# Layer 1's pass of a graph network: types DMA, key counts and pair copies of a step in another order on ScalarE

**Trace summary.** The page is one execution under the profiler, slowest core; times in us unless marked ns, Lnnn a source line. Parts: engine busy times, 40 slices in busy tenths (PEclk is TensorE's granted clock), DMA queues, the critical chain, the costliest instruction groups (busy, mean ns, idle before and its releaser), DMA issues. The chain is left out here.

```text
span 11589.5 us, 202068 instructions
## 1 busy us (share of the span) xinstructions
PE 5869.2 (51%) x47058; PEld 4839.9 (42%) x47058; DVE 5329.5 (46%) x22698; ACT 2279.7 (20%) x7270; POOL 8338.2 (72%) x7621
## 2 busy tenths in 40 slices
PE   3444444743333333676137777777754444444441
PEld 2333333532222223566137767767743333333331
DVE  6666666555555555777112222232253333333335
ACT  1111111424445445100000020020032222222221
POOL 6777777256666665677777757757758888888886
PEclk9999999955555555777569878988955555555555
DMA  3222223253333333566124434434445555555554
GB/s 101 79 79 79 79 79 79 104 88 84 87 85 87 85 87 73 150 166 172 30 71 142 137 114 142 139 113 138 128 107 95 103 101 96 103 97 99 103 95 109
DMA packets 1070096, 1188.56 MB, mean 103 GB/s; under 512 B 625432, under 2 KB 891230, under 8 KB 1044446
## 3 DMA queue, kind: packets, MB, share of 16 engines
q1 hardware_dynamic: 561744, 951.16, 25.1%
q0 software_dynamic: 415232, 165.05, 13.8%
q10 hardware_dynamic: 93040, 71.51, 2.5%
HBM read 991.93 MB, written 195.09 MB: 102 GB/s over the span
## 5 line engine op out<-in xcount | busy, mean ns | idle before, releaser
L472 POOL DMA_INDIRECT gathered_p<-table_l,index_p x3136 | 3057.4, 975 | 1174.8 <-issue 927.8
L1989 POOL DMA_INDIRECT sum<-summed_p,row_index_p x1568 | 2465.8, 1573 | 525.1 <-issue 464.1
L512 PE MATMUL chunk_sum_p<-onehot_p,gathered_p 128*48 128x128 f32 x6272 | 1509.3, 422 | 1910.9 <-DVE onehot_p L645 1387.7
L1062 POOL DMA_INDIRECT gathered_p<-table_l,index_p x1824 | 1743.9, 956 | 714.4 <-issue 545.8
L512 PEld LDWEIGHTS chunk_sum_p<-onehot_p,gathered_p 128*48 128x48 f32 x6272 | 1139.2, 196 | 2209.6 <-DVE onehot_p L645 1335.3
L1094 PE MATMUL block_sum_p<-parts_p,counts_p 128*128 128x144 bf16 x16758 | 1172.0, 236 | 0.0
L1094 PEld LDWEIGHTS block_sum_p<-parts_p,counts_p 128*128 128x128 fp8e4 x16758 | 1140.4, 103 | 42.1 <-issue 42.1
L855 POOL DMA_INDIRECT cells<-count_p,cell_index_p x960 | 941.8, 981 | 299.6 <-issue 219.0
L1083 PE MATMUL chunk_sum_p<-onehot_p,gathered_p 128*48 128x128 f32 x3648 | 521.8, 295 | 927.9 <-DMA gathered_p<-table_l,index_p 874.9
L2010 PE MATMUL hid_ps_p<-attr_t_p,filter_w_p 80*96 80x256 f32 x784 | 452.1, 680 | 904.5 <-DMA attr_t_p<-in_ea_t 904.5
L1153 DVE TENSOR_TENSOR accT_p<-accT_p,chunk_sum_p 48x128 f32 x456 | 127.5, 280 | 1578.9 <-PE chunk_sum_p L1083 1526.5
(11 more groups left out here) (248 smaller groups left out, 9873.1 us busy)
## 6 DMA issues: line engine op xcount, KB each, us to landing
counts_p<-cells SPq DMA_DIRECT2D x342, 784.0 KB, 5.8
line_p<-in_src_lines SPq DMA_DIRECT2D x392, 256.0 KB
line_p<-in_dst_lines SPq DMA_DIRECT2D x392, 256.0 KB
dst_b_p<-in_dst_lines SPq DMA_DIRECT2D x98, 1024.0 KB
src_b_p<-in_src_lines SPq DMA_DIRECT2D x98, 1024.0 KB, 7.9
cells<-zero_cells_row_p SPq DMA_DIRECT2D x57, 1568.0 KB
gathered_p<-table_l,index_p POOLq DMA_INDIRECT x4960, 2.4
attr_p<-in_attr SPq DMA_DIRECT2D x98, 384.0 KB, 3.7
```

The lines of the kernel that those rows point to most:

```text
L472: pool.indirect_dma_start(gathered[c][:, j, :], None, table, bass.IndirectOffsetOnAxis(ap=index[c // HC][:, t:t + 1], axis=0),).then_inc(r ...
L512: mm = pe.matmul(chunk_sum[c % PB][0:F, 0:WIN], gathered[c][:, j, 0:F], onehot[c % OH][:, j, :], start=(j == 0), stop=(j == 3))
L1062: pool.indirect_dma_start(gathered[c][:, j, :], None, table_l2, bass.IndirectOffsetOnAxis(ap=index[c // HC][:, t:t + 1], axis=0),).then_in ...
L1989: pool.indirect_dma_start(sums[(c % 2) * 4 + j], bass.IndirectOffsetOnAxis(ap=index[c // HC][:, t:t + 1], axis=0), summed[c % 4][:, j, :], ...
```

**Starting point.**

| | before |
|---|---|
| time, median of 3 runs | 11,597.85 us |
| the profiled execution's own time | 11,591.63 us |
| its span in the trace | 11,589.5 us |
| GpSimd busy | 8,338.2 us (72%) |
| TensorE busy | 5,869.2 us (51%) |
| VectorE busy | 5,329.5 us (46%) |
| ScalarE busy | 2,279.7 us (20%) |

**Reference program.**

```python
# layer 1
h1 = relu(einsum('ni,rij->nrj', inputs, weight1) + bias1)
h2 = einsum('nrj,rjo->nro', h1, weight2)
msg = h2[src, rel_type] * norm
agg = segment_sum(msg, dst, num_segments=N)
out = relu(agg + bias2)
...
# layer 3, the logit of an edge
ei = emb[atom_z[src]]
ej = emb[atom_z[dst]]
adapt_logit = sum(ei * (ej @ adaptW.T), axis=-1, keepdims=True)
```

**Change tried.** Within a step of the loop ScalarE runs `count_same` of the step before right behind the issue of the types DMA, ahead of the wait for the pair products and their copies. Before, it ran behind the copies and the store. The first step, which counts nothing, is as it was.

```diff
                                 act.dma_start(types[:, :], A["type_line"][:, bass.ds(s * (BPS * P), BPS * P)]
                                               .broadcast_to([NZ, BPS * P])).then_inc(types_loaded, 16)
+                                if not first:
+                                    for k in range(KR):
+                                        count_same(s - 1, k)
                                 for b in range(BPS):
                                     act.wait_ge(found, s * BPS + b + 2)
                                     if not first and b == 0:
...
                             with act.Fori(1, STEPS) as s:
                                 step_of(s, False)
-                                for k in range(KR):
-                                    count_same(s - 1, k)
                             act.wait_ge(pair_stored, STEPS * 16)
```

**After the run.** New time over old: 0.9821, so faster.

The changed kernel takes 11,388.22 us, the median of four runs (11,380.48 to 11,394.6), where the kernel before took 11,596.79 us beside it: 208.6 us less, a ratio of 0.9821 with a 95% interval of 0.9804 to 0.9838. The profiled execution took 11,380.48 us and its span is 11,378.3 us, 211.2 us less than before.

What follows compares the result with a forecast made beforehand. GpSimd's gathers were to bound layer 1's pass: 1568 x 1.26 = about 1,980 us plus 22 us tail, against 2,243 us now, saving about 240 us; forecast 11,365 us, range 11,335 to 11,415.

Steps and rivals of the forecast that it cites:

- Its sum: Layer 1's pass, first gather to next stage's first copy: 2,243 us now, less 2,002 us, saves about 240 us.
- chance of 0.96: Whole kernel: chance given to a faster time; same got 0.03 and slower 0.01.
- a loop that the change opened: Layer 1's pass: types DMA, issued after the count, closes a loop; VectorE stops once in each of 49 steps, 697.3 us.
- gain at the end of the pass: End of layer 1's pass: the count after the last copy, part of today's tail, is gone too; no separate size.
- 697 us of waiting: VectorE in layer 1's pass: 697.3 us waiting for the types' DMA, of which not all comes back.
- GpSimd's gathers would become the limit: Layer 1's pass with the loop open: 1568 gathers need about 1,980 us.
- 1,568 gathers at 1.26 us: GpSimd in layer 1: 962 ns a gather plus 0.3 us routine idle time, about 1,980 us in all.
- The tail: Behind layer 1's last gather: an estimated 22 us for its landing, last sum, row store and stage change.
- gathers slow down once the other engines are busy beside them: Layer 1, strongest way to no gain: at 1.41 us a gather, time stays about 11,600 us; same time, chance 0.03.
- Layer 0's rate of 988 + 296 ns a gather: GpSimd in layer 0 waits almost only for issue; at that rate layer 1 would save about 205 us.

**Why the prediction was right in its mechanism, and 23 us too low.**

The prediction said 11,365 us (11,335 to 11,415) and the kernel took 11,388.22 us. Its sum put the saving at about 240 us, which would be 11,358 us; the forecast stands 7 us above its own sum, and no reason is given. The saving is 208.6 us, so the sum was 31 us too hopeful. The chance of 0.96 for a faster kernel holds as long as any gain clear of the scatter counts (0.9804 to 0.9838); if only 2% or more were to count, it was far too high, for the forecast itself was a gain of 2.0%, and 1.8% was measured.

**The main cause is a loop that the change opened.** It had been argued that the load of the node types stood in ScalarE's program behind the key count, the count behind the copies of the pair products, the products behind the types: copy, count, load, one-hot, chunks 2 to 6, copy, once round in each step. That is shown. With only the issue of that load moved to SyncE, and count and copies left in their old order, the kernel took 11,362.76 us, 0.9811 of the kernel before. Its pass was 224.1 us shorter: 34.4 us of that is a single stop near the start, told below, and about 190 us the loop. With the change itself a step fell from 44.2 to 40.5 us, and VectorE's wait for the types from 697.3 to 52.6 us. The new order of count and copies, by itself, is worth about 20 us: with the load on SyncE in both orders the times are 11,362.76 and 11,344.94 us, and the traces show 20.7 us less between the last copies and the next stage, since the last count no longer trails the pass. So of the 209.8 us by which the change shortened the pass, about 189 us are the loop and about 21 us the order, whose gain at the end of the pass the prediction had named too.

**Why 697 us of waiting gave 209 us.** The prediction held that GpSimd's gathers would become the limit. That is shown as well. They run nearly back to back now, 962 ns each and 0.30 us of idle time before almost every one, and VectorE waits 519.5 us for TensorE's sums in place of the types. A memset of 0.53 us put on GpSimd in front of every chunk's gathers made the changed kernel about 152 us longer, 149 us having been worked out for a pass that GpSimd sets; in the kernel before, where GpSimd waited about 4 us in each step, the same memset cost 16 us.

**The step that was mis-sized: that GpSimd would lose all its waits.** The sum took 1,568 gathers at 1.26 us, about 1,980 us. From the first gather's start to the last one's end it is 2,023.7 us (the last one ends at 4391.98, the first starts at 2368.29), 44 us more. One stop of 36.57 us near the start makes up most of that; other short waits for sums and indices make up the rest. Before step 1's types ScalarE stores the keys and a guard and waits for them (the record of the guard's issue alone lasts 50.62 us), and so issues these types only at 2,479 us; VectorE waits 52.64 us for them and the gathers run out of free buffers. The kernel before had the same stop, 34.36 us, inside the 694.5 us of idle time that the prediction read as one kind of wait. It is no part of the loop. With the load on SyncE and the changed order the stop is gone, and the kernel took 0.9795 of the time before instead of 0.9821. What the gathers need without any wait came out as said, 1,508.0 + 471.4 = 1,979.4 us, but by luck: unrounded, the rows that the prediction used give 1,508.9 + 461.7 = 1,970.6 us.

**The tail was over-allowed.** 22 us were set aside from the last gather to the next stage, an allowance that was not worked out from any row; it is 9.4 us (4401.39 - 4391.98). 44 us too few and 12.6 us too many leave the 31 us.

**The ways it could have gone wrong did not come.** It had been feared that gathers slow down once the other engines are busy beside them; they take 962 ns before and after. Layer 0's rate of 988 + 296 ns a gather, named as support, would have given a saving of about 205 us (208 us unrounded). That lies near the truth by luck: layer 1's gathers run at 962 + 301 ns, and what ate the rest was the one stop.

The Trainium skill, "Perfetto Trace Analysis", section "Optimization Strategy", advises to find the gaps on the engine that one is optimizing, the semaphore behind each and the instruction that will update it. The trace agrees, with one addition: the gaps on GpSimd, 185.5 us behind chunk sums in the kernel before, had their root three engines away: TensorE waited for VectorE's one-hots, VectorE for the types, and ScalarE issued those late.

The Trainium skill, "DMA: Bandwidth & Descriptors", section "Issuing engines are not separate DMA queues", says that issuing DMAs from several engines at once saves only the issue time, which is usually small beside the DMA itself. Here moving one DMA per step, of 0.31 us issue time, to another engine saved 216 us (11,578.91 - 11,362.76; 49 issues are 15 us), because the program that issued it stood in waits and a count; the measurement decides for this case.

**What to carry to other kernels.**

A load belongs in its engine's program right where its buffer comes free, ahead of long work that does not need it; behind such work it can close a loop through other engines, and the loop, not any engine's busy time, then sets the step. To price opening such a loop, take the next floor and not the wait: here the gathers' start-to-start time times their number. And split an idle time by single waits before it is written off, for a large one at the start may have another cause than the many small ones.

**What was not expected of the hardware.**

Work on GpSimd between two indirect DMAs is partly free. Two gathers start 1.25 us apart, of which 0.30 us is idle; with a memset of 0.22 us between them the idle time in front of the second shrinks to 0.16 us and they start 1.32 us apart. The wide memset, with 0.53 us on average, adds about 0.39 us a chunk (152 us over 392 chunks). The Trainium skill, "Perfetto Trace Analysis", section "GPSIMD Engine Instruction", advises to time GpSimd by the spacing of starts and not by the reported spans; the trace agrees, as the small memset's span of 0.22 us overstates its cost of 0.07 us threefold.

VectorE's one-hots slow down beside a wide memset on GpSimd, and not beside its gathers. With the memset of 0.53 us in the changed kernel, four one-hots in a row took 1.36 us (median of 129 such groups, 2,600 to 4,300 us) where a memset fell among them and 1.11 us where none did; in the changed kernel without memsets they took 1.11 us, whether a gather ran beside them or not. Why is not shown.
